# Row stage with a guest: stores ahead of loads on the DMA queue, all pieces ahead of the forward products on TensorE

## The chip, the cores and the metric

One core of a Trainium2 chip runs the whole program. The metric is the device time of one execution in microseconds (us). Before the change three executions gave 7992.25, 7993.77 and 7997.16 us; the median is 7993.77 us.

## The reference

Two state-space image layers follow each other on x of shape (8, 96, 48, 48). The change lies in the first layer, in the scans along image rows:

```python
x_2d = silu(conv3x3(x_ssm) + conv_b)                 # depthwise, 192 channels
def sel(xs): return (xs @ W_sB, xs @ W_sC, softplus(xs @ W_sd + b_sd))
x_row = transpose(x_2d, (0, 2, 3, 1)).reshape(b * H, W, D_INNER)
B1, C1, d1 = sel(x_row)
# per token: h = exp(dt * A) * h + dt * B * x ;  y = sum over 16 states of h * C ;  + x * D
y1 = scan_dir(x_row, A, B1, C1, d1, D, False)
y2 = scan_dir(x_row, A, B1, C1, d1, D, True)
# the same along columns (y3, y4), then merge, gate, project; then a second layer with one long scan
```

## The kernel before

The program is a row of stages, each a function of its own: `bidir_block("row")` with a guest, `bidir_block("col")`, merge, a second projection, one long scan, a norm. Only the first is touched. It ends near 2,700 us of the span.

**Row stage.** The work is cut into 48 tiles of 8 image rows x 48 tokens. A tile takes two steps, one for each half of 96 of the 192 channels: the *even* step (h = 0) and the *odd* step (h = 1). In each step
- TensorE (PE) makes 12 *pieces* (`fill`, L864 and L870): six of exp's argument (decay), six of the input (drive), into two PSUM banks by turns. A piece waits until ScalarE (ACT) has evicted the one two before it.
- ACT evicts each piece (L944, L947) into `decay[h]` and `drive[h]`.
- VectorE (DVE) scans forwards into `ahead` (L986), of which there is one buffer, and then backwards in place (L992).
- PE sums over the 16 states: three *forward products* from `ahead` (`reduce` with d = 0, L884), made in the next step, and three *backward products* (d = 1), made one step later still. The forward scan of a step waits until the forward products of the step before are done (`summed[0]`), since they read the same `ahead`.
- ACT copies both results to `y_sb` (L927), and SyncE's queue (SP) stores them. `y_sb` has two buffers, so a copy waits for the store of the tile two before.

**Guest.** In the same steps the `Projection` object makes what later tiles need, three tiles ahead of the scans: convolution of three 128-token parts (`convolve`, L529; *part 0, 1, 2*), silu, transpose, the product with W_sC (L562), the products with W_sd and W_sB (*second share*, L570; parts 0, 1, 2), softplus, and a record of bf16 pieces in DRAM, `rec`. Its methods `tensor(pe, s, n)` and `scalar(act, s, n)` are called after piece n of every step and hold a hand-written table: which work belongs behind which n in an even and an odd step. On DVE it puts `rest` (L660) before the forward scan and `rec` low parts (L673) between the scans of an even step, and two operations on `vals` (L667, L669) between the scans of an odd step. These wait for ACT: `rest` for the high parts of `rec` (L631), the low parts for the middle ones (L636, *mid*, which stands behind the silu and its two table loads), `vals` for the logarithm (L626).

**Queue.** SP issues every DMA in the order of the code and blocks on each wait. Per tile: 1 load of C and 34 loads of one tile from `rec` (L783 to L799), the guest's image load (L499), its stores of activation and C (L503 to L507), its store of `rec` (L513), six y stores (L812). The loop on each engine holds two tiles (four steps).

Of the kernel before, what the change touches and what calls it, by code (L numbers as in the profile page):

```python
# [32 lines left out]
DI = 2 * CM  # L33
HD = DI // 2
NS = 16
# [16 lines left out]
TAPS = 9  # L52
# [371 lines left out]
class Projection:  # L424
# [107 lines left out]

    def tensor(self, pe, s, n):
        cur = s.at(0)
        if not cur:
            return
        S, place, trip = cur
        g = 2 * trip + place // 2
        if place % 2 == 0:
            if n == 3:  # L540
# [7 lines left out]
        else:  # L548
# [4 lines left out]
            if n == 5:  # L553
# [10 lines left out]
            if n in (8, 11):  # L564
                if n == 11:
                    pe.wait_ge(self.c_copied, g + 1)
                for sub in (0, 1) if n == 8 else (2,):
                    for h in range(2):
                        rows = HD + 1 - h
                        mm = pe.matmul(self.bank[:, sub // 2, sub % 2 * 256:sub % 2 * 256 + DI + NS], self.x_cm[0:rows, h, sub * 128:sub * 128 + 128],  # L570
                                       self.w_sel[0:rows, h, :], start=(h == 0), stop=(h == 1))
                if n == 11:
                    mm.then_inc(self.sel_ready, 1)

    def scalar(self, act, s, n):
# [12 lines left out]
        if cur and cur[1] % 2 == 1:  # L588
# [7 lines left out]
            if n == 6:  # L596
# [5 lines left out]
            if n == 9:  # L602
# [6 lines left out]
        if old and old[1] % 2 == 0:  # L609
            g = 2 * old[2] + old[1] // 2  # L610
            if n == 0:
# [5 lines left out]
            if n == 1:  # L617
# [6 lines left out]
            if n == 2:  # L624
                act.wait_ge(self.sp_step, 4 * g + 3)
                act.activation(self.mag[:], self.mag[:], ACT.Ln, bias=1.0).then_inc(self.sp_step, 1)  # L626
            if n == 9:
# [4 lines left out]
        if old and old[1] % 2 == 1:  # L632
# [4 lines left out]
            if n == 9:  # L637
# [38 lines left out]
def bidir_block(nc, ctx, tag, kind, a_log, consts, scratch, first_dir, operands, project=None):  # L676
# [92 lines left out]
    def _(sp):  # L769
# [7 lines left out]
        def step(s):  # L777
            if at := s.at(LEAD):
# [21 lines left out]
            if guest:  # L800
                if at := s.at(0):
                    guest.sync_load(sp, *at)
                if at := s.at(1):
                    guest.sync_store_x(sp, *at)
                if at := s.at(2):
                    guest.sync_store_rec(sp, *at)
            if at := s.at(LEAD + 3):
                i, k, b = at
                for d in range(DIRS):
                    sp.wait_ge(y_copied[d], 2 * i + 2)  # L810
                    for a in range(SETS):
                        sp.dma_start(y_view(b, k, a)[:, :, (first_dir + d) * DI:(first_dir + d + 1) * DI],  # L812
                                     y_sb[k % 2][d][:, a, :]).then_inc(y_stored[k % 2], 16)
# [29 lines left out]
    def _(pe):  # L843
# [45 lines left out]
        def step(s):  # L889
# [6 lines left out]
            for n in range(FILLS):  # L896
# [1084 lines left out]
```

## Time and profile before

| what | value |
|---|---|
| median of three executions | 7993.77 us |
| profiled execution, its own time | 8000.34 us |
| its span | 7998.5 us |
| busy PE / DVE / ACT / POOL over the span | 73% / 77% / 58% / 24% |
| busy PE / DVE / ACT from 1,000 to 1,500 us (row stage) | 398 / 399 / 320 us of 500 |
| granted TensorE clock there | 0.84 |

The span is the time from the first to the last instruction of the profiled execution; 1.8 us lie around it. In a row of the time line there stand the start, the duration, the engine, the line, the operation, what it writes and reads, how many instructions are merged, and in brackets how long the engine sat idle before and whom it waited for. A clock of 1.00 is 2.4 GHz, 0.50 is 1.2 GHz.

### The profile page before, as it was taken

What the parts mean: (1) busy time and instruction counts of PE and PEld (TensorE: products, weight loads), DVE (VectorE), ACT (ScalarE), POOL (GpSimd) and SP (SyncE); (2) the same over time, 40 slices, a digit from 0 to 9 for tenths busy, and PEclk for the clock granted to TensorE, in tenths of its full rate; (3) what the DMA queues carried; (4) which work ended last, traced back from release to release, by engine and by line L of the source; (5) the groups of instructions that cost most, each with busy time, mean ns of one, the idle gap of its engine ahead of it and who ended that gap; (6) DMA issues with size and microseconds to landing.
All of it is one profiled execution on the core that took longest, in us unless ns stands there. A gap on an engine that the chain in (4) does not pass through costs nothing. (4 is left out here: it accounts for less than half of the span.)

```text
span 7998.5 us, 178227 instructions
## 1 busy us (share of the span) xinstructions
PE 5845.8 (73%) x69896; PEld 3778.7 (47%) x69896; DVE 6150.1 (77%) x2272; ACT 4640.2 (58%) x6152; POOL 1905.3 (24%) x1025
## 2 busy tenths in 40 slices
PE   7877878878777466666666679989984555555587
PEld 5555555555555344444444445568871222222243
DVE  4887777888778799999999953323338999999754
ACT  5666666666666455555555521137765666666565
POOL 0000000000001288888888810001110000000001
PEclk7888888888888778787888889999996777777788
DMA  3333333333333233333333345523443333333354
GB/s 59 66 70 66 65 68 61 72 68 61 70 67 68 42 52 52 53 53 53 53 53 53 54 130 169 166 84 105 110 106 57 55 56 55 55 55 54 67 120 99
DMA packets 1156800, 584.36 MB, mean 73 GB/s; under 512 B 932336, under 2 KB 1109824, under 8 KB 1146880
## 3 DMA queue, kind: packets, MB, share of 16 engines
q1 hardware_dynamic: 1156096, 574.29, 36.3%
q8 instruction: 525, 8.60, 0.5%
q14 instruction: 179, 1.47, 0.1%
HBM read 363.16 MB, written 211.17 MB: 72 GB/s over the span
## 5 line engine op out<-in xcount | busy, mean ns | idle before, releaser
L835 POOL TENSOR_TENSOR c_diag<-col_c_raw,col_mask 128x96 f32<-128x96 f32 x192 | 1555.1, 8128 | 413.3 <-PE col_p_y L884 333.2
L986 DVE TENSOR_TENSOR_SCAN row_ahead<-row_decay,row_drive 128x4704 f32<-128x4704 f32 x96 | 956.1, 9960 | 144.1 <-ACT row_drive L947 144.1
L986 DVE TENSOR_TENSOR_SCAN col_ahead<-col_decay,col_drive 128x4704 f32<-128x4704 f32 x96 | 965.0, 10052 | 34.2 <-ACT col_drive L947 34.2
L1348 DVE TENSOR_TENSOR_SCAN seq_inputs<-seq_decay,seq_inputs 128x1568 f32<-128x1568 f32 x288 | 983.6, 3416 | 3.2
L992 DVE TENSOR_TENSOR_SCAN col_drive<-col_decay,col_drive 128x4704 f32<-128x4704 f32 x96 | 955.9, 9957 | 3.3
L992 DVE TENSOR_TENSOR_SCAN row_drive<-row_decay,row_drive 128x4704 f32<-128x4704 f32 x96 | 955.4, 9952 | 0.2
L947 ACT ACTIVATE col_drive<-col_p_fill 128x768 f32<-128x768 f32 x576 | 507.9, 924 | 567.7 <-PE col_p_fill L870 565.1
L529 PE MATMUL row_p_bank<-row_p_w_conv,row_p_x_var 96*128 96x192 f32 (+1 forms) x2592 | 651.6, 399 | 241.3 <-ACT row_p_x_var L584 218.8
L947 ACT ACTIVATE row_drive<-row_p_fill 128x768 f32<-128x768 f32 x576 | 526.5, 925 | 442.5 <-PE row_p_fill L870 436.6
L944 ACT ACTIVATE row_decay<-row_p_fill,row_neg_a 128x768 f32<-128x768 f32 x576 | 575.3, 1012 | 343.9 <-PE row_p_fill L864 335.2
L835 POOL TENSOR_TENSOR c_diag<-row_c_raw,row_mask 128x96 f32<-128x96 f32 x192 | 122.5, 669 | 2519.6 <-PE row_p_y L884 2432.5
L1287 ACT ACTIVATE seq_inputs<-seq_p_fill 128x768 f32<-128x768 f32 x576 | 528.2, 917 | 306.4 <-DVE seq_inputs L1348 158.8
L944 ACT ACTIVATE col_decay<-col_p_fill,col_neg_a 128x768 f32<-128x768 f32 x576 | 556.4, 1033 | 255.3 <-DVE col_drive L992 137.2
L884 PE MATMUL col_p_y<-col_ahead,c_diag 128*32 128x96 f32 x9216 | 457.9, 353 | 315.5 <-issue 171.1
L529 PEld LDWEIGHTS row_p_bank<-row_p_w_conv,row_p_x_var 96*128 96x128 f32 (+1 forms) x2592 | 509.8, 228 | 329.2 <-ACT row_p_x_var L584 237.4
L1290 ACT ACTIVATE seq_decay<-seq_decay 128x768 f32<-128x768 f32 x576 | 556.6, 966 | 181.9 <-DVE seq_decay L1329 172.9
L1184 PE MATMUL seq_p_fill<-u_rows,b_diag 48*128 48x96 bf16 x4608 | 242.2, 238 | 559.1 <-DVE seq_decay L1329 559.1
L1329 DVE TENSOR_TENSOR seq_decay<-seq_p_fill,seq_neg_a 128x768 f32<-128x768 f32 x576 | 520.9, 945 | 37.9 <-PE seq_p_fill L1178 25.2
L884 PE MATMUL col_p_y<-col_drive,c_diag 128*32 128x96 f32 x9216 | 459.0, 354 | 114.8 <-DVE col_drive L992 110.6
L884 PEld LDWEIGHTS col_p_y<-col_ahead,c_diag 128*32 128x32 f32 x9216 | 326.2, 136 | 374.1 <-issue 182.2
L1184 PEld LDWEIGHTS seq_p_fill<-u_rows,b_diag 48*128 48x128 bf16 x4608 | 140.2, 108 | 724.5 <-DVE seq_decay L1329 693.3
L884 PE MATMUL row_p_y<-row_ahead,c_diag 128*32 128x96 f32 x9216 | 456.0, 353 | 23.2 <-DVE row_ahead L986 12.1
(162 smaller groups left out, 9545.4 us busy)
## 6 DMA issues: line engine op xcount, KB each, us to landing
u_rows<-rec_dram SPq DMA_DIRECT2D x1152, 72.0 KB
merge_y_in<-y_dram SPq DMA_DIRECT2D x48, 1152.0 KB, 5.6
rec_dram<-row_p_rec SPq DMA_DIRECT2D x48, 972.0 KB, 5.4
dt_rows<-rec_dram SPq DMA_DIRECT2D x576, 72.0 KB
u_rows<-u_seq_dram SPq DMA_DIRECT2D x576, 72.0 KB
y_dram<-row_y_sb SPq DMA_DIRECT2D x288, 96.0 KB, 2.7
y_dram<-col_y_sb SPq DMA_DIRECT2D x288, 96.0 KB, 2.2
b_diag<-rec_dram SPq DMA_DIRECT2D x1536, 4.5 KB
```

The costliest lines, as they stand in the source:

```text
L529: mm = pe.matmul(self.bank[:, sub // 2, sub % 2 * 256:sub % 2 * 256 + DI], self.x_var[0:rows, dx, at:at + 128], self.w_conv[0:rows, tap, : ...
L835: c = pool.tensor_tensor(c_diag[k][:, j::4, j * SEQ:(j + 1) * SEQ], c_raw[k][:, j::4].unsqueeze(2).broadcast_to([128, STEPS // 4, SEQ]), m ...
L884: mm = pe.matmul(p_y[d][32 * col:32 * col + 32, one * HD:(one + 1) * HD], c_diag[par][:, t, :], state[:, :, 1 + t], start=(j == 0), stop=( ...
L944: act.activation(place_of(decay[h], group), pieces(p_fill[n % RING]), ACT.Exp, scale=neg_a[:, 0:1]).then_inc(decay_out, 1)
L947: act.activation(place_of(drive[h], group), pieces(p_fill[n % RING]), ACT.Copy).then_inc(drive_out, 1)
L986: dve.tensor_tensor_scan(flat(ahead[:]), flat(decay[h][:]), flat(drive[h][:]), 0.0, ALU.mult, ALU.add).then_inc(scanned[0], 1)
L992: dve.tensor_tensor_scan(flat(drive[h][:])[:, back], flat(decay[h][:])[:, back], flat(drive[h][:])[:, back], 0.0, ALU.mult, ALU.add).then_ ...
L1184: mm = pe.matmul(bank[:, half, t * HD:(t + 1) * HD], b_diag[par][k_rows, t0 + t, :], u_rows[par][k_rows, t0 + t, ch], start=True, stop=True)
L1287: act.activation(place_of(to, n), pieces(p_fill[n % RING]), ACT.Copy).then_inc(drive_out, 1)
L1290: act.activation(place_of(decay[h], n), place_of(decay[h], n), ACT.Exp).then_inc(decay_done, 1)
L1329: dve.tensor_tensor(dst, src, by, ALU.mult).then_inc(decay_out, 1)
L1348: v = dve.tensor_tensor_scan(tile, flat(decay[h][:, third * HD // 3:(third + 1) * HD // 3, :]), tile, 0.0, ALU.mult, ALU.add)
```

## The change

Three edits, all in the row stage.

1. SP: within a step the stores stand first, then the image load, then the y stores, then the loads of a tile. The guest's stores move by one tile (lag 2 and 3 in place of 1 and 2).
2. PE: the three forward products leave their places behind pieces 6, 7 and 8 and follow behind piece 11. The guest is called once more behind them (n = 12): in an even step with convolution part 1, in an odd one with the product for C and parts 0 and 1 of the second share. Part 2 of the second share moves behind piece 0 of the next even step.
3. ACT and PE: the table of n moves. In an even step the copies to `vals`, the magnitudes and the logarithm each come one n later, convolution part 0 starts at 4 in place of 3, and the high parts of `rec` at 11 in place of 9. In an odd step the transposes and the copy to `x_cm` come one later, the copies of C and the last `rec` copies at 11 in place of 9.

```diff
+    def select(self, pe, sub):
...
     def tensor(self, pe, s, n):
+        if old and old[1] % 2 == 0 and n == 0:
+            pe.wait_ge(self.c_copied, 2 * old[2] + old[1] // 2 + 1)
+            self.select(pe, 2).then_inc(self.sel_ready, 1)
-            if n in (3, 4, 5):
-                self.convolve(pe, 0, range(3 * (n - 3), 3 * (n - 2)))
-            if n in (9, 10, 11):
-                self.convolve(pe, 1, range(3 * (n - 9), 3 * (n - 8)))
+            if n in (4, 5, 6):
+                self.convolve(pe, 0, range(3 * (n - 4), 3 * (n - 3)))
+            if n == 12:
+                self.convolve(pe, 1, range(TAPS))
...
-            if n == 8:
+            if n == 12:
                 pe.wait_ge(self.x_cm_done, g + 1)
...
+                self.select(pe, 0)
+                self.select(pe, 1)
@@ SP
+            if guest:
+                if at := s.at(3):
+                    guest.sync_store_rec(sp, *at)
+                if at := s.at(2):
+                    guest.sync_store_x(sp, *at)
+                if at := s.at(0):
+                    guest.sync_load(sp, *at)
+            if at := s.at(LEAD + 3):
...
             if at := s.at(LEAD):
...
-            if guest:
-                if at := s.at(0):
-                    guest.sync_load(sp, *at)
-                if at := s.at(1):
-                    guest.sync_store_x(sp, *at)
-                if at := s.at(2):
-                    guest.sync_store_rec(sp, *at)
-            if at := s.at(LEAD + 3):
@@ PE
-                if fwd and n in (6, 7, 8):
-                    if n == 6 and fwd[1] % 2 == 0:
-                        pe.wait_ge(c_built, 2 * fwd[2] + fwd[1] // 2 + 1)
-                    reduce(fwd[0], fwd[1] % 2, fwd[1] // 2, 0, n - 6)
                 if guest:
                     guest.tensor(pe, s, n)
+            if fwd:
+                if fwd[1] % 2 == 0:
+                    pe.wait_ge(c_built, 2 * fwd[2] + fwd[1] // 2 + 1)
+                for one in range(SETS):
+                    reduce(fwd[0], fwd[1] % 2, fwd[1] // 2, 0, one)
+            if guest:
+                guest.tensor(pe, s, FILLS)
```

**PE at the end of an even step, before.** The rows are L870 = drive piece, L884 from `row_ahead` = forward product, L529 = convolution.

```order
L884 MATMUL row_p_y<-row_ahead,c_diag 32x96 [waits row_y_copied0,row_scanned0]
L884 MATMUL row_p_y<-row_ahead,c_diag 32x96 x15
L857 REGISTER_ALU
L870 MATMUL row_p_fill<-u_rows,b_diag 128x96 [waits row_decay_out]
L870 MATMUL row_p_fill<-u_rows,b_diag 128x96 x7
L884 MATMUL row_p_y<-row_ahead,c_diag 32x96 x16
L870 MATMUL row_p_fill<-u_rows,b_diag 128x96 [waits row_drive_out]
L870 MATMUL row_p_fill<-u_rows,b_diag 128x96 x7
L884 MATMUL row_p_y<-row_ahead,c_diag 32x96 x16
L870 MATMUL row_p_fill<-u_rows,b_diag 128x96 [waits row_drive_out]
L870 MATMUL row_p_fill<-u_rows,b_diag 128x96 x7
L529 MATMUL row_p_bank<-row_p_w_conv,row_p_x_var 128x192 x3
```

The same place with the change, down to the first piece of the odd step (L864):

```order
L870 MATMUL row_p_fill<-u_rows,b_diag 128x96 [waits row_drive_out]
L870 MATMUL row_p_fill<-u_rows,b_diag 128x96 x7
L870 MATMUL row_p_fill<-u_rows,b_diag 128x96 [waits row_drive_out]
L870 MATMUL row_p_fill<-u_rows,b_diag 128x96 x7
L870 MATMUL row_p_fill<-u_rows,b_diag 128x96 [waits row_drive_out]
L870 MATMUL row_p_fill<-u_rows,b_diag 128x96 x7
L877 REGISTER_ALU
L884 MATMUL row_p_y<-row_ahead,c_diag 32x96 [waits row_y_copied0,row_scanned0]
L884 MATMUL row_p_y<-row_ahead,c_diag 32x96 x47
L529 MATMUL row_p_bank<-row_p_w_conv,row_p_x_var 128x192 x9
L864 MATMUL row_p_fill<-dt_rows,row_spread 128x384 [waits row_drive_out]
```

The products now stand behind the last piece in one block, and the nine taps of part 1 between them and the next step's first piece.

**PE at the end of an odd step, over the loop's branch, before.** L562 is the product for C, L570 the second share.

```order
L562 MATMUL row_p_bank<-row_p_x_cm,row_p_w_c 16x384 [waits row_p_x_cm_done]
L562 MATMUL row_p_bank<-row_p_x_cm,row_p_w_c 16x384
L570 MATMUL row_p_bank<-row_p_w_sel,row_p_x_cm 128x208 x4
L870 MATMUL row_p_fill<-u_rows,b_diag 128x96 [waits row_drive_out]
L870 MATMUL row_p_fill<-u_rows,b_diag 128x96 x7
...
L570 MATMUL row_p_bank<-row_p_w_sel,row_p_x_cm 128x208 [waits row_p_c_copied]
L570 MATMUL row_p_bank<-row_p_w_sel,row_p_x_cm 128x208
L83 REGISTER_ALU
L83 COMPARE_AND_BRANCH
L864 MATMUL row_p_fill<-dt_rows,row_spread 128x384 [waits row_drive_out,row_loaded1]
```

With the change (lines shift: L570 is now the product for C, L536 the second share):

```order
L884 MATMUL row_p_y<-row_ahead,c_diag 32x96 [waits row_y_copied0,row_scanned0,row_c_built]
L884 MATMUL row_p_y<-row_ahead,c_diag 32x96 x47
L570 MATMUL row_p_bank<-row_p_x_cm,row_p_w_c 16x384 [waits row_p_x_cm_done]
L570 MATMUL row_p_bank<-row_p_x_cm,row_p_w_c 16x384
L536 MATMUL row_p_bank<-row_p_w_sel,row_p_x_cm 128x208 x4
L83 REGISTER_ALU
L83 COMPARE_AND_BRANCH
L864 MATMUL row_p_fill<-dt_rows,row_spread 128x384 [waits row_drive_out,row_loaded1]
L864 MATMUL row_p_fill<-dt_rows,row_spread 128x384
L536 MATMUL row_p_bank<-row_p_w_sel,row_p_x_cm 128x208 [waits row_p_c_copied]
```

The guest's last products leave the row of pieces and stand behind the forward products; the one that waits for the copy of C stands behind the next step's first piece.

**SP, one tile of the loop, with the change.** Before, the lines of the loads (L797 to L813 here) stood ahead of the image load (`row_p_xp`), and the y stores came last.

```order
L513 DMA rec_dram<-row_p_rec 128x3x1296
L503 DMA xact_dram<-row_p_x_cm 96x2x384
L505 DMA c_row_dram<-row_p_c_rows 16x8x48
L507 DMA c_col_dram<-row_p_c_cols 16x48x8
L499 DMA row_p_xp<-in_x 96x500
L790 DMA y_dram<-row_y_sb_0 16x8x192 x3
L790 DMA y_dram<-row_y_sb_1 16x8x192 x3
L797 DMA row_c_raw<-c_row_dram 128x48
L806 DMA dt_rows<-rec_dram 8x24x192 x3
L810 DMA u_rows<-rec_dram 8x24x192 x6
L813 DMA b_diag<-rec_dram 6x24x16 x8
```

The y stores come ahead of the tile's loads, and the image load, which waits for the guest's cut of the tile before, ahead of both.

## Rows read from the trace of the kernel before

**Rows 1.** The page's head.
```profile
span 7998.5 us, 178227 instructions
```
**Rows 2.** Time line of DVE, `rest` of the first and the last regular tile, 43 tiles apart.
```profile
171.60 1.41 DVE L660 TENSOR_TENSOR row_p_rest<-row_p_vals,row_p_rec 128x1200 f32<-128x1200 f32 x1 [1.30 <-ACT row_p_rec L631]
...
2524.12 1.41 DVE L660 TENSOR_TENSOR row_p_rest<-row_p_vals,row_p_rec 128x1200 f32<-128x1200 f32 x1 [4.22 <-ACT row_p_rec L631]
```
**Rows 3.** Time line of DVE, one tile, from an odd step's forward scan.
```profile
1292.24 9.96 DVE L986 TENSOR_TENSOR_SCAN row_ahead<-row_decay,row_drive 128x4704 f32<-128x4704 f32 x1 [2.66 <-ACT row_drive L947]
1303.83 0.76 DVE L667 SCALAR_TENSOR_TENSOR row_p_vals<-row_p_vals,row_p_mag 128x576 f32<-128x576 f32 x1 [1.63 <-ACT row_p_mag L626]
...
1305.30 9.95 DVE L992 TENSOR_TENSOR_SCAN row_drive<-row_decay,row_drive 128x4704 f32<-128x4704 f32 x1
1319.37 1.41 DVE L660 TENSOR_TENSOR row_p_rest<-row_p_vals,row_p_rec 128x1200 f32<-128x1200 f32 x1 [4.12 <-ACT row_p_rec L631]
1321.26 9.96 DVE L986 TENSOR_TENSOR_SCAN row_ahead<-row_decay,row_drive 128x4704 f32<-128x4704 f32 x1 [0.48 <-ACT row_drive L947]
1333.09 1.41 DVE L673 TENSOR_TENSOR row_p_rec<-row_p_rest,row_p_rec 128x1200 bf16<-128x1200 f32 x1 [1.86 <-ACT row_p_rec L636]
...
1347.11 9.96 DVE L986 TENSOR_TENSOR_SCAN row_ahead<-row_decay,row_drive 128x4704 f32<-128x4704 f32 x1 [2.75 <-ACT row_drive L947]
```
**Rows 4.** Waits from 200 to 2500 us: total us, times, longest.
```profile
PE row_p_bank L529 <- ACT row_p_x_var L584: 203.3, 42, 6.8
...
ACT row_y_sb L927 <- DMA y_dram<-row_y_sb: 135.1, 41, 5.3
...
PE row_p_fill L864 <- issue: 53.4, 21, 3.3
```
**Rows 5.** Time line of ACT in the same tile.
```profile
1292.43 1.04 ACT L944 ACTIVATE row_decay<-row_p_fill,row_neg_a 128x768 f32<-128x768 f32 x1 [0.27 <-PE row_p_fill L864]
...
1299.69 0.41 ACT L927 ACTIVATE row_y_sb<-row_p_y 128x288 f32<-128x288 f32 x1 [4.24 <-DMA y_dram<-row_y_sb]
...
1303.13 0.67 ACT L626 ACTIVATE row_p_mag<-row_p_mag 128x576 f32<-128x576 f32 x1
...
1331.85 1.20 ACT L636 ACTIVATE row_p_rec<-row_p_rest 128x1200 bf16<-128x1200 f32 x1
1332.96 1.90 ACT L944 ACTIVATE row_decay<-row_p_fill,row_neg_a 128x768 f32<-128x768 f32 x2
...
1335.53 0.79 ACT L601 ACTIVATE row_p_x_cm<-row_p_bank 96x768 f32<-96x768 f32 x1
...
1345.26 1.64 ACT L947 ACTIVATE row_drive<-row_p_fill 128x768 f32<-128x768 f32 x2
```
**Rows 6.** Time line of PE in the same tile.
```profile
1303.28 2.29 PE L529 MATMUL row_p_bank<-row_p_w_conv,row_p_x_var 96*128 96x192 f32 x6 [5.91 <-ACT row_p_x_var L584]
...
1317.25 1.24 PE L529 MATMUL row_p_bank<-row_p_w_conv,row_p_x_var 96*128 96x192 f32 x6
...
1321.33 0.34 PE L864 MATMUL row_p_fill<-dt_rows,row_spread 24*128 24x384 bf16 x2
...
1329.35 1.57 PE L884 MATMUL row_p_y<-row_drive,c_diag 128*32 128x96 f32 x32
...
1339.55 1.47 PE L562 MATMUL row_p_bank<-row_p_x_cm,row_p_w_c 96*16 96x384 f32 x4
1340.95 1.68 PE L570 MATMUL row_p_bank<-row_p_w_sel,row_p_x_cm 97*128 97x208 f32 x8
```
**Rows 7.** Time line of SP's queue in the same tile.
```profile
1292.19 5.85 SPq L812 DMA_DIRECT2D y_dram<-row_y_sb  x6
...
1315.68 7.23 SPq L799 DMA_DIRECT2D b_diag<-rec_dram  x8
```
**Rows 8.** Stretches of 2 us: busy PE, PEld, DVE, ACT, POOL; granted clock; DMA.
```profile
1280.00:1282.00 2.00, 2.00 (x52) 1.52 (x44) 2.00 (x1) 1.99 (x4) 0.00 (x0) 0.52 0.04 8
...
1284.00:1286.00 2.00, 2.00 (x28) 0.94 (x20) 2.00 (x1) 0.75 (x2) 0.00 (x0) 1.00 0.00 0
```

More of the change, by code:

```diff
@@ L531, in convolve @@
         return mm
-    def tensor(self, pe, s, n):
[L534 to L540, printed above, removed]
+    def select(self, pe, sub):
+        for h in range(2):
+            rows = HD + 1 - h
+            mm = pe.matmul(self.bank[:, sub // 2, sub % 2 * 256:sub % 2 * 256 + DI + NS], self.x_cm[0:rows, h, sub * 128:sub * 128 + 128],
+                           self.w_sel[0:rows, h, :], start=(h == 0), stop=(h == 1))
+        return mm
+    def tensor(self, pe, s, n):
+        cur, old = s.at(0), s.at(2)
+        if old and old[1] % 2 == 0 and n == 0:
+            pe.wait_ge(self.c_copied, 2 * old[2] + old[1] // 2 + 1)
+            self.select(pe, 2).then_inc(self.sel_ready, 1)
+        if cur and cur[1] % 2 == 0:
+            g = 2 * cur[2] + cur[1] // 2
+            if n == 4:
                 pe.wait_ge(self.x_cut, g + 1)
@@ L543, in tensor @@
                     pe.wait_ge(self.sel_copied, g)
-            if n in (3, 4, 5):
-                self.convolve(pe, 0, range(3 * (n - 3), 3 * (n - 2)))
-            if n in (9, 10, 11):
-                self.convolve(pe, 1, range(3 * (n - 9), 3 * (n - 8)))
-        else:
+            if n in (4, 5, 6):
+                self.convolve(pe, 0, range(3 * (n - 4), 3 * (n - 3)))
+            if n == 12:
+                self.convolve(pe, 1, range(TAPS))
+        if cur and cur[1] % 2 == 1:
+            g = 2 * cur[2] + cur[1] // 2
             if n in (0, 1, 2):
@@ L552, in tensor @@
                     mm.then_inc(self.conv_ready, 1)
-            if n == 5:
+            if n == 6:
                 pe.wait_ge(self.silu_done, g + 1)
@@ L563, in tensor @@
                 mm.then_inc(self.c_ready, 1)
[L564 to L573, printed above, removed]
+                self.select(pe, 0)
+                self.select(pe, 1)
     def scalar(self, act, s, n):
@@ L595, in scalar @@
                 act.preload_act_table_set("natural_log_exp_and_others")
-            if n == 6:
+            if n == 7:
                 act.wait_ge(self.tr_ready, g + 1)
@@ L601, in scalar @@
                 act.activation(self.x_cm[0:HD], self.bank[0:HD, :, 0:CH], ACT.Copy).then_inc(self.x_cm_done, 1)
-            if n == 9:
+            if n == 11:
                 act.wait_ge(self.c_ready, g + 1)
@@ L610, in scalar @@
             g = 2 * old[2] + old[1] // 2
-            if n == 0:
+            if n == 1:
                 act.wait_ge(self.sel_ready, g + 1)
@@ L623, in scalar @@
                 act.activation(self.mag[:], self.mag[:], ACT.Exp, scale=-1.0).then_inc(self.sp_step, 1)
-            if n == 2:
+            if n == 3:
                 act.wait_ge(self.sp_step, 4 * g + 3)
                 act.activation(self.mag[:], self.mag[:], ACT.Ln, bias=1.0).then_inc(self.sp_step, 1)
-            if n == 9:
+            if n == 11:
                 act.wait_ge(self.u_done, g + 1)
@@ L636, in scalar @@
                 act.activation(self.rec[:, :, REC:2 * REC], self.rest[:], ACT.Copy).then_inc(self.mid_done, 1)
-            if n == 9:
+            if n == 11:
                 act.wait_ge(self.lo_done, g + 1)
@@ L777, in step @@
         def step(s):
+            if guest:
[6 more added lines that the diff above has]
+            if at := s.at(LEAD + 3):
+                i, k, b = at
+                for d in range(DIRS):
+                    sp.wait_ge(y_copied[d], 2 * i + 2)
+                    for a in range(SETS):
+                        sp.dma_start(y_view(b, k, a)[:, :, (first_dir + d) * DI:(first_dir + d + 1) * DI],
+                                     y_sb[k % 2][d][:, a, :]).then_inc(y_stored[k % 2], 16)
             if at := s.at(LEAD):
```

8 lines of the change are left out of this document (1 added, 7 removed).

## The prediction

> **What bounds the kernel now.** I read the waits of the row stage first, then the time lines of DVE, PE, ACT and SP over one tile, then the granted clock. The change touches the row stage alone, so the page's shares over the whole span [rows 1] say little. The stage is regular: `rest` comes once per tile, first at 171.60 and last at 2524.12 us with 43 tiles between [rows 2], so a tile takes (2524.12 - 171.60) / 43 = 54.71 us. Of this DVE's four scans and four guest operations fill 4 x 9.95 + 2 x 1.41 + 2 x 0.76 = 44.1 us; DVE is the busiest engine and still idles 10 us per tile.
>
> Where it idles shows what holds it [rows 3]. From the odd step's forward scan (1292.24) to the even one's (1321.26) are 29.0 us. In it DVE waits 1.6 us for the logarithm and 4.1 us for the high parts of `rec`: ACT is late there. ACT is late because its copy of the last tile's y stood 4.24 us for the y store [rows 5], which SP had only begun to issue at 1292.19 [rows 7]; behind that copy stand the cuts of the image, so PE waits 5.9 us with its convolution [rows 6] and restarts at the low clock (2.29 us for three taps against 1.24). These waits come with every tile: 135.1 us in 41 times on ACT, 203.3 us in 42 on PE [rows 4]. From the even scan to the next odd one (1347.11) are 25.85 us, with 1.9 us of waiting for *mid* and 2.75 us for the last drive piece [rows 3]. So the stage is a ring PE - ACT - DVE, not one full engine.
>
> **The change, even step (odd scan to even scan, now 29.0 us).** Let 0 be the odd forward scan's start, which is also the end of the forward products before it.
> - PE now first does the product for C and parts 0 and 1 of the second share: 1339.55 to 1342.63 = 3.1 us [rows 6], then the first piece at 3.0 and its eviction at about 3.4 (an estimate: 0.4 us from the start of a piece).
> - ACT then runs to the logarithm's end without a gap, if the y store has landed. The same work before: 1292.43 to 1299.69 less the wait of 4.24, 3.02 us; 1299.69 to the logarithm's end at 1303.80, 4.11 us; and one decay eviction more, as the logarithm moves behind it, 1.90 / 2 = 0.95 us [rows 5]. Sum 8.1, end at 11.5. Before it was 11.56: the 4.24 us saved pay for the later start.
> - DVE: two `vals` operations 1.47 (1303.83 to 1305.30), backward scan 9.95, `rest` 1.41 [rows 3]: the even scan starts at 24.3, if the high parts are there.
> - They are. After the logarithm ACT has two decay and six drive evictions, a copy of y and the high parts: 2 x 0.95 + 6 x 0.82 [rows 5] + 0.4 + 1.2 = 8.4. The pieces make it wait for a backward product and two thirds of a convolution, 1.57 + 2 x 1.24 = 4.05 us on PE [rows 6], of which the evictions hide more than half; so 21 to 22, and DVE's backward scan ends at 22.9. The forward products follow the last piece (18.8) with 3 x 1.53 = 4.6 and end at 23.4, also earlier. So DVE sets the end: **24.3 us** in place of 29.0.
>
> **Odd step (even scan to odd scan, now 25.85 us).** Let 0 be the even forward scan's start; PE finished its products at -0.9.
> - The nine taps of part 1 now come before the odd step's first piece: 3 x 1.2 = 3.6, so this piece is at 2.7; before, it was at 0.07 (1321.33). From that piece to *mid*'s end the order is unchanged: 1331.85 + 1.20 - 1321.33 = 11.7 us [rows 5, 6]. *Mid* ends at 14.4, where it ended at 11.8. Here the change costs 2.6 us.
> - DVE: low parts 1.33, backward scan 9.95: it ends at 25.7.
> - PE and ACT: after *mid* two decay evictions, two drive, `x_cm`, one drive, the copy of y, two drive come before the last drive: 1.9 + 5 x 0.82 + 0.8 + 0.4 = 7.2 [rows 5], so the last eviction begins at 21.5, its piece about 0.9 earlier, at 20.6; three products add 4.6 to 4.9, so 25.5. The product for C and the second share (3.1 us), which stood in this row before, are gone from it.
> - Both branches tie at **25.8 us**: no gain here.
>
> **Loop branch.** PE stood 53.4 us in 21 times at the first piece for nothing that shows [rows 4], 2.5 us once in two tiles. Nothing covers it where it now stands; at worst all of it shifts the even step: +1.25 us per tile. At best PE's sequencer passes the branch while the second share runs, and it costs nothing. I take the worst: it is what the row shows.
>
> **What costs nothing, and its cover.** SP: the y store is now wanted a whole tile after its issue. The image load waits for the cut of the tile before, which ends near 8.6 in the even step (the 11.5 above less four operations of ACT, some 2.9); y stores and 34 loads, 1292.19 to 1322.91 = 30.7 us [rows 7], then end near 40, and the first piece that needs them comes at 50.1 + 3.0 = 53. The cover is 13 us; without it each us late is a us per tile. Guest stores come a tile later in the queue's order, but in time only some us, and the next overwrite is most of a tile away. The start of the stage shifts by about 1 us once. Behind the last guest tile DVE scans without a gap already.
>
> **Sum.** 24.3 + 25.8 + 1.25 = 51.4 us per tile against 54.71; 3.3 x 43 = 142 us. Against the profiled execution (span 7998.5, own time 8000.34) that is 7858; the median of the runs stands 6.6 us lower, so I forecast **7852 us**. The sum's own bounds: branch hidden and ties a little better, 50.0 per tile, -203 (7791); every hand-over 0.2 us slower and part of a block at the low clock, 53.0, -74 (7920).
>
> **The clock, where it speaks against the change.** With the products taken out, the last drive pieces leave PE mostly idle for 4 to 8 us, and the clock will drop there: before, after idling in the odd step, it was 0.52 in the stretch 1280 to 1282, while products ran, and 1.00 from 1284 on [rows 8]. Three products (4.6 us) therefore lift it, and now exactly three products stand between the idle pieces and the guest's block. So I price the block at the full clock. The Trainium skill, page "TensorE: Matmul & The Clock Gate", section "HAM oscillation — how this bites in real kernels", says that bursts of matmuls parted by waits can each start at the throttled clock, every time round; by that rule the block would run slow in every step and the result would be the slower rival below. The trace bears this out only where a convolution itself came first after the wait (2.29 us for three taps) [rows 6].
>
> **Rivals.**
> 1. *Slower: the guest's block runs at the low clock in each step.* Part 1 and the first third of part 2 take 2.29 / 1.24 of their time, + 4 x 1.05 = 4.2; the product for C and the second share + 0.85 x 3.1 = 2.6 [rows 6]; 6.8 us per tile, all in the ring. 51.4 + 6.8 = 58.2, +150 us: 8144. It decides from 3.3 us per tile, about part 1 alone. For it: the long idle ahead. Against: the three products between. Chance 0.09.
> 2. *No change: part 1 alone is slow (+3.2) or a new wait of that size takes the y store's place*, for one in the queue. Tile 54.6, 7990. Chance 0.05.
> 3. *Smaller gain*, 53.0 to 54.2 per tile: 7920 to 7972, about 7940. Chance 0.14.
> 4. *Larger gain*: the branch is hidden and the logarithm or *mid* comes early enough that DVE nearly fills, 48.5 to 50 per tile, about 7760. DVE's own work of 44.1 is the floor. Chance 0.10.
> 5. *It does not do what it says*: the loads come late, and the y store's wait returns as a wait of PE for its rows. The 13 us of cover speak against it; I count it with 2.
>
> **How the numbers follow.** The forecast has 0.62, with 7790 to 7920. The range takes in rival 3's nearer part and half of rival 4: 7765 to 7945. Faster by over 0.2% (16 us, about what a measurement of this kernel can tell): 0.62 + 0.14 + 0.10 = 0.86; within: 0.05; slower: 0.09.
>
> **What would show it.** ACT's wait for the y store gone and PE's wait for the image cut down to a us or so; odd scan to even scan 24 to 27 us with DVE working through to `rest`; even scan to odd scan 25 to 27 us, with DVE's wait for *mid* grown from 1.9 to about 4.5 us. It is wrong if part 1 or the second share take twice their time, if PE waits for loads, or if the odd step grows by over 3 us.

## The result, and the profile after

The changed kernel takes 7743.08 us (median of three executions, 7730.89 to 7748.56) against 7993.77 us: ratio 0.9683, 95% interval 0.9661 to 0.9705. That is 251 us less; 142 were predicted, and the time lies 22 us below the range. The page's head and the first and the last regular `rest` on VectorE's time line:

```profile
span 7729.1 us, 178243 instructions
```
```profile
155.69 1.38 DVE L660 TENSOR_TENSOR row_p_rest<-row_p_vals,row_p_rec 128x1200 f32<-128x1200 f32 x1
...
2264.94 1.38 DVE L660 TENSOR_TENSOR row_p_rest<-row_p_vals,row_p_rec 128x1200 f32<-128x1200 f32 x1
```

A tile now takes (2264.94 - 155.69) / 43 = 49.05 us; it was 54.71 [rows 2]. That is 5.66 x 43 = 243 us. The first regular tile comes 15.9 us earlier. Together 259 of the 269 us by which the spans differ [rows 1]. Of the other 10, 2 lie between the last regular `rest` and the stage's last scan (2686.24 before, 2425.05 after), and 8 in the later stages, which were not changed.

VectorE over one tile, from an odd step's forward scan with the loop's branch ahead of it and from one without it:

```profile
1212.84 9.96 DVE L989 TENSOR_TENSOR_SCAN row_ahead<-row_decay,row_drive 128x4704 f32<-128x4704 f32 x1
...
1236.84 9.96 DVE L989 TENSOR_TENSOR_SCAN row_ahead<-row_decay,row_drive 128x4704 f32<-128x4704 f32 x1
1251.58 1.41 DVE L673 TENSOR_TENSOR row_p_rec<-row_p_rest,row_p_rec 128x1200 bf16<-128x1200 f32 x1 [4.79 <-ACT row_p_rec L636]
...
1262.78 9.93 DVE L989 TENSOR_TENSOR_SCAN row_ahead<-row_decay,row_drive 128x4704 f32<-128x4704 f32 x1
1273.40 0.76 DVE L667 SCALAR_TENSOR_TENSOR row_p_vals<-row_p_vals,row_p_mag 128x576 f32<-128x576 f32 x1 [0.69 <-ACT row_p_mag L626]
...
1284.74 1.38 DVE L660 TENSOR_TENSOR row_p_rest<-row_p_vals,row_p_rec 128x1200 f32<-128x1200 f32 x1
1286.04 9.95 DVE L989 TENSOR_TENSOR_SCAN row_ahead<-row_decay,row_drive 128x4704 f32<-128x4704 f32 x1
```

Against [rows 3], `rest` no longer waits, the logarithm is waited for 0.7 us in place of 1.6, and the one long wait left is that for mid, 4.79 us. The even step (odd to even forward scan) is 1286.04 - 1262.78 = 23.3 us here, the odd step 25.9. The means over the 43 tiles, used below throughout: **even 23.63, odd 25.42**; before 29.00 and 25.71.

TensorE around the two hand-overs of that tile:

```profile
1215.83 0.34 PE L864 MATMUL row_p_fill<-dt_rows,row_spread 24*128 24x384 bf16 x2 [0.40 <-issue]
...
1232.41 4.35 PE L884 MATMUL row_p_y<-row_ahead,c_diag 128*32 128x96 f32 x96
1236.69 3.20 PE L529 MATMUL row_p_bank<-row_p_w_conv,row_p_x_var 96*128 96x192 f32 x18
1239.82 0.33 PE L864 MATMUL row_p_fill<-dt_rows,row_spread 24*128 24x384 bf16 x2
...
1257.89 4.39 PE L884 MATMUL row_p_y<-row_ahead,c_diag 128*32 128x96 f32 x96
1262.07 1.47 PE L570 MATMUL row_p_bank<-row_p_x_cm,row_p_w_c 96*16 96x384 f32 x4
1263.47 1.68 PE L536 MATMUL row_p_bank<-row_p_w_sel,row_p_x_cm 97*128 97x208 f32 x8
1265.08 0.33 PE L864 MATMUL row_p_fill<-dt_rows,row_spread 24*128 24x384 bf16 x2
```

The nine taps of part 1 take 3.20 us and the product for C 1.47: the guest's block runs at full clock, and the odd step's first piece comes 3.0 us behind the scan at 1236.84, the even one's 2.3 us behind the scan at 1262.78. Over the tiles the means are 2.3 us for the odd one, and for the even one 2.5 without the branch and 2.8 with it. Four stretches follow: the forward products of the even step's end; the last pieces, the forward products and the guest's block of the odd step's end. The columns are the stretch, its length, TensorE's busy time with its count, the granted clock, the share of DMA and GB/s:

```profile
1232.00:1236.00 4.00, 3.86 (x92) 1.00 0.69 79
1256.00:1258.00 2.00, 1.04 (x20) 0.50 0.00 0
1258.00:1262.00 4.00, 4.00 (x96) 0.60 0.00 0
1262.00:1266.00 4.00, 4.00 (x26) 1.00 0.00 0
```

At the odd step's end the products begin low (1.2 GHz) and the block behind them has 2.4 GHz, as argued from [rows 8]. At the even step's end the clock had not dropped at all, so nothing had to be lifted ahead of part 1. The Trainium skill, page "TensorE: Matmul & The Clock Gate", section "HAM oscillation — how this bites in real kernels", says that bursts of matmuls parted by waits can each start throttled; the trace agrees for the odd step's pieces and products (0.50 and 0.60) and not for the block (1.00).

The waits from 200 to 2500 us that answer to [rows 4] and to the terms of the sum:

```profile
DVE row_p_rec L673 <- ACT row_p_rec L636: 177.0, 43, 4.8
...
DVE row_p_vals L667 <- ACT row_p_mag L626: 43.0, 42, 1.5
...
PEld row_p_bank L529 <- ACT row_p_x_var L584: 15.8, 42, 0.4
...
PE row_p_fill L864 <- issue: 6.5, 20, 0.7
...
DVE row_ahead L989 <- PE row_p_y L884: 5.7, 14, 0.7
...
PE row_p_fill L864 <- DMA b_diag<-rec_dram: 2.5, 1, 2.5
```

ScalarE's wait for the y store (135.1) is gone from the list, TensorE's 203.3 for the image cut are 15.8 of weight loads, and the 53.4 behind the branch are 6.5. TensorE waited for its rows once. The queue over a tile:

```profile
1270.80 0.35 SPq L499 DMA_DIRECT2D row_p_xp<-in_x  x1
1271.40 5.35 SPq L790 DMA_DIRECT2D y_dram<-row_y_sb  x6
1276.84 0.53 SPq L797 DMA_DIRECT2D row_c_raw<-c_row_dram  x1
...
1294.43 7.17 SPq L813 DMA_DIRECT2D b_diag<-rec_dram  x8
```

The loads follow from 1276.84 and the last is issued by 1294.43 + 7.17 = 1301.6, 38.8 us behind the odd scan (predicted near 40); its first reader comes a tile after 1265.08. The cover was 13 us in the prediction and is 12.5.

### The profile page after: what moved, and what is told of

Read it like the earlier page. It is cut to its first block and busy times, and to the rows that moved or that the text cites. A ratio compares the mean times of both kernels' runs of the same rounds, so it can differ in the third digit from the quotient of the medians.

```text
span 7729.1 us, 178243 instructions
## 1 busy us (share of the span) xinstructions
PE 5650.6 (73%) x69896; PEld 3756.5 (49%) x69896; DVE 6138.8 (79%) x2272; ACT 4557.8 (59%) x6152; POOL 1907.2 (25%) x1025
## 3 DMA queue, kind: packets, MB, share of 16 engines
q14 instruction: 179, 1.47, 0.1%
## 5 line engine op out<-in xcount | busy, mean ns | idle before, releaser
L884 PE MATMUL col_p_y<-col_drive,c_diag 128*32 128x96 f32 x9216 | 458.5, 354 | 398.1 <-DVE col_drive L995 397.2
L884 PEld LDWEIGHTS col_p_y<-col_drive,c_diag 128*32 128x32 f32 x9216 | 328.3, 138 | 512.6 <-DVE col_drive L995 382.5
L1332 DVE TENSOR_TENSOR seq_decay<-seq_p_fill,seq_neg_a 128x768 f32<-128x768 f32 x576 | 521.0, 945 | 38.1 <-PE seq_p_fill L1181 25.4
L950 ACT ACTIVATE row_drive<-row_p_fill 128x768 f32<-128x768 f32 x576 | 495.7, 933 | 88.7 <-PE row_p_fill L870 88.3
L529 PE MATMUL row_p_bank<-row_p_w_conv,row_p_x_var 96*128 96x192 f32 (+1 forms) x2592 | 524.5, 347 | 31.2 <-DVE row_p_w_conv L651 22.7
L950 ACT ACTIVATE col_drive<-col_p_fill 128x768 f32<-128x768 f32 x576 | 482.4, 937 | 8.7 <-PE col_p_fill L870 5.9
L529 PEld LDWEIGHTS row_p_bank<-row_p_w_conv,row_p_x_var 96*128 96x128 f32 (+1 forms) x2592 | 429.6, 196 | 105.3 <-issue 81.2
L884 PE MATMUL row_p_y<-row_drive,c_diag 128*32 128x96 f32 x9216 | 454.8, 352 | 29.7 <-DVE row_drive L995 29.7
L870 PE MATMUL row_p_fill<-u_rows,b_diag 48*128 48x96 bf16 x4608 | 222.0, 231 | 339.8 <-ACT row_drive L950 198.8
```

The costliest lines, as they stand in the source:

```text
L884: mm = pe.matmul(p_y[d][32 * col:32 * col + 32, one * HD:(one + 1) * HD], c_diag[par][:, t, :], state[:, :, 1 + t], start=(j == 0), stop=( ...
L950: act.activation(place_of(drive[h], group), pieces(p_fill[n % RING]), ACT.Copy).then_inc(drive_out, 1)
L1332: dve.tensor_tensor(dst, src, by, ALU.mult).then_inc(decay_out, 1)
```

## The experiments

Eleven kernels; each is compared with the kernel before on the same chip, whose median was 7991 to 7996 us.

**1. The queue's new order alone** (the kernel before with the SP part of the change; TensorE and ScalarE untouched).

```diff
+            if guest:
+                if at := s.at(3):
+                    guest.sync_store_rec(sp, *at)
...
+            if at := s.at(LEAD + 3):
...
             if at := s.at(LEAD):
```

> The kernel before with the new order of SP's queue alone; PE and ACT keep their old tables. Theory (the y store's wait was the larger part): ACT's 4.2 us wait for the y store goes, odd scan to even scan falls from 29.0 to about 25, even to odd stays at 25.7, so about 50.7 per tile against 54.7, some 170 us less than before. It also shows the loop's branch again: PE's wait for nothing at the first piece stays near 2.5 us once in two tiles. Rival (the order on PE is the larger part): the stall moves to PE's convolution, the tile stays above 53 us and the time within 75 us of before.

Measured: 7752.75 us, ratio 0.9704 (0.9678 to 0.9730). Even step 23.95, odd 25.32: a tile of 49.27. So the queue alone gives nearly the whole gain, 240 us where I expected some 170. ScalarE's wait for y is gone; the branch still costs (wait 57.3 us in 21 times, even step 23.03 without it and 24.92 with it).

**2. TensorE's and ScalarE's edits alone** (the changed kernel with the old order and lags of the queue).

```diff
             if at := s.at(LEAD):
...
+            if guest:
+                if at := s.at(0):
+                    guest.sync_load(sp, *at)
...
+            if at := s.at(LEAD + 3):
```

> The changed kernel with the old order of SP's queue. Theory: ACT waits again for the y store, about 4 to 5 us from the copy of y in each even step, the logarithm ends near 15.5 after the odd scan's start, and DVE's backward scan waits for it: odd to even 27.5 to 28.5, even to odd 25.4, 53 to 54 per tile, 40 to 90 us less than before. Rival: the new PE order gains its part alone, since the piece work has slack; then odd to even stays below 25.5 and the time is within 100 us of the changed kernel.

Measured: 8025.08 us, ratio 1.0036 (1.0025 to 1.0048): a little slower than before, where I had expected 40 to 90 us less. Even step 29.86, odd 25.69. ScalarE waits for the y store longer than ever:

```profile
ACT row_y_sb L930 <- DMA y_dram<-row_y_sb: 252.0, 41, 7.0
```

6.1 us each time against 3.3 before [rows 4]. The edits lengthen the wait themselves: they put the product for C and ScalarE's copies of C at the end of the odd step, and in the old order the store of C, which waits for these copies, stands ahead of the y stores:

```profile
1295.17 9.96 DVE L989 TENSOR_TENSOR_SCAN row_ahead<-row_decay,row_drive 128x4704 f32<-128x4704 f32 x1 [0.38 <-PE row_p_y L884]
...
1297.84 0.33 SPq L505 DMA_DIRECT2D c_row_dram<-row_p_c_rows  x1
...
1299.67 5.54 SPq L812 DMA_DIRECT2D y_dram<-row_y_sb  x6
```

The store of C comes 2.7 us behind the odd scan, where it came 1.9 us ahead of it (1290.35 in the rows of experiments 3 and 4, against 1292.24 [rows 3]), and the y stores 4.5 us behind it, where they began with it [rows 7].

**3 and 4. Which part of the queue's order?** The kernel before with only the y stores moved to the front of a step, and with only the guest's stores (with their new lags) and its image load moved there:

```diff
@@ y stores only (sp_y)
+            if at := s.at(LEAD + 3):
+                i, k, b = at
...
             if at := s.at(LEAD):
@@ guest only (sp_guest)
+            if guest:
+                if at := s.at(3):
+                    guest.sync_store_rec(sp, *at)
...
             if at := s.at(LEAD):
```

> The kernel before with one edit: within a step of the queue only the y stores move to the front; the guest's image load and its stores stay where they were, behind the loads of a tile, with their old lags. My theory, the y store stood behind the store of the record and its wait, and nothing else of the queue's order matters: ScalarE's wait for the y store (135 us in 41 times) is gone, odd to even scan is about 24 us in place of 29.0, even to odd stays 25 to 26, and the kernel is within 30 us of the whole new order alone (7753). Rival, the guest's earlier image load and stores matter too: over 60 us of the gain of the whole order is missing, so above 7815.

> The kernel before with the other half: the guest's stores (with the new lags) and its image load move to the front, the y stores stay last, behind the 34 loads. Theory, what held the y store was the wait of the record's store ahead of it, not the loads: the y stores then come about 40 us into a tile, ten or more ahead of the copy that needs them, ScalarE's wait is gone and the kernel is within 40 us of 7753. Rival, the 34 loads ahead of the y stores hold them as much (about 30 us): ScalarE keeps a wait of 2 us or more in each tile and the kernel is at 7850 or above.

Measured: 7760.05 (0.9705, 0.9688 to 0.9721) and 7759.72 (0.9703, 0.9687 to 0.9719), even steps 23.82 and 23.93: either half gives all of it but some 7 us (7752.75 for the whole order), and the rival with the 34 loads fell. In the queue's time line of the kernel before, the rows ahead of the y stores of [rows 7], and then of the two kernels the y stores and what they follow:

```profile
1281.70 0.36 SPq L503 DMA_DIRECT2D xact_dram<-row_p_x_cm  x1
1290.35 0.33 SPq L505 DMA_DIRECT2D c_row_dram<-row_p_c_rows  x1
1290.77 0.38 SPq L507 DMA_DIRECT2D c_col_dram<-row_p_c_cols  x1
1291.48 0.41 SPq L513 DMA_DIRECT2D rec_dram<-row_p_rec  x1
```
```profile
1281.12 0.41 SPq L513 DMA_DIRECT2D rec_dram<-row_p_rec  x1
1281.78 5.79 SPq L783 DMA_DIRECT2D y_dram<-row_y_sb  x6
```
```profile
1255.77 9.16 SPq L806 DMA_DIRECT2D b_diag<-rec_dram  x8
1265.56 4.41 SPq L812 DMA_DIRECT2D y_dram<-row_y_sb  x6
1281.23 0.45 SPq L513 DMA_DIRECT2D rec_dram<-row_p_rec  x1
```

The wait in the queue of before stands ahead of the store of C (1282 to 1290), whose data ScalarE makes at the end of the odd step; my expectation put it on the record's store behind it. And with only the y stores moved they still follow the record directly. Which tile's y goes out there tells why the wait is gone nonetheless: counted by ScalarE's copies, four per tile, the y that goes out at 1292.19 before had its last copy at 1228.73, so it lay finished for 63 us, and the copy that reuses its buffer stands at 1295.45. With y alone at the front of a step, at the same lag, it is the next tile's y that goes out at this turn: last copied at 1274.00, stored at 1281.78, 8 us. With the guest's stores at the front it is 44 us (1221.42 to 1265.56) and the reuse comes at 1285.30; in the changed kernel 15 us (1256.21 to 1271.40), the reuse at 1316.63. So the disease was a finished store that took its turn a tile late, behind stores that were not finished; the number of loads ahead of it didn't matter (with the guest's stores in front, all 34 still stand ahead of y).

**5. The branch.** The changed kernel with part 2 of the second share back at the end of the odd step, so that a wait (for the copies of C) stands right ahead of the loop's branch again.

```diff
-        if old and old[1] % 2 == 0 and n == 0:
-            pe.wait_ge(self.c_copied, 2 * old[2] + old[1] // 2 + 1)
-            self.select(pe, 2).then_inc(self.sel_ready, 1)
...
                 self.select(pe, 1)
+                pe.wait_ge(self.c_copied, g + 1)
+                self.select(pe, 2).then_inc(self.sel_ready, 1)
```

> The changed kernel with part 2 of the second share put back at the end of the odd step, ahead of the loop's branch, where it waits for the copy of C. Theory (the branch is cheap now because nothing that waits stands right ahead of it, so PE's sequencer passes it while the engine still works): at the branch PE waits 2 to 3 us again, odd to even grows by about 2.5 us more in steps at the branch than in the others, where it grows by 0.5 to 1; about 2 us per tile, 80 us more than the changed kernel. Rival (the branch is hidden by the products or the code's place, whatever stands ahead of it): steps at the branch and others grow alike, by under 1 us, at most 40 us more.

Measured: 7828.78 us (0.9795, 0.9778 to 0.9811), 86 us more than the changed kernel. Even step 24.24 without the branch and 27.26 with it. TensorE's row behind the branch, and the sum of such waits:

```profile
1256.77 2.45 PE L536 MATMUL row_p_bank<-row_p_w_sel,row_p_x_cm 97*128 97x208 f32 x12
1262.30 0.82 PE L863 MATMUL row_p_fill<-dt_rows,row_spread 24*128 24x384 bf16 x4 [3.08 <-issue]
```
```profile
PE row_p_fill L863 <- issue: 61.6, 21, 3.2
```

2.9 us in each second tile, where the changed kernel has 0.3. Not all of the 86 us is the branch: the even step grows by 0.7 us where there is none, as the tile's first piece now stands behind part 2 and its wait. What the branch adds is (27.26 - 24.24) - (23.75 - 23.52) = 2.8 us in each second tile, some 60 us. The Trainium skill, page "Runtime: NRT & Kernel Launch", section "Instruction fetch mechanics", says that a taken branch out of the current window must fetch its target before execution goes on; the trace agrees in so far as the stall of 2.9 us stands right behind the branch; no row shows the fetch itself. In the changed kernel the branch costs 0.3 us. My reading, which the experiment bears out, is that TensorE's sequencer there reaches the branch while the 3.2 us of the guest's block still run, as the block doesn't have to wait.

**6. The forward products.** The changed kernel with only the forward products back behind pieces 6, 7 and 8; the guest's block stays at the end.

```diff
+                if fwd and n in (6, 7, 8):
+                    if n == 6 and fwd[1] % 2 == 0:
+                        pe.wait_ge(c_built, 2 * fwd[2] + fwd[1] // 2 + 1)
+                    reduce(fwd[0], fwd[1] % 2, fwd[1] // 2, 0, n - 6)
...
-            if fwd:
...
-                for one in range(SETS):
-                    reduce(fwd[0], fwd[1] % 2, fwd[1] // 2, 0, one)
```

> The changed kernel with the three forward products put back behind pieces 6, 7 and 8; the guest keeps its new places. Theory (in the odd step PE's row of pieces, products and part 1 is a chain, and the products cost the same wherever they stand in it): the last piece comes about 3 us later in each step, but the step's tail is 4.4 us shorter; odd to even grows to about 25.5, since the high parts of rec come later, even to odd falls to about 23; the tile is 48.5 to 49.5, within 25 us of the changed kernel. Rival (products behind the pieces are what gained): the tile goes back above 51, 85 us or more over the changed kernel.

Measured: 7645.38 us (0.9562, 0.9546 to 0.9578), 98 us *less* than the changed kernel. Odd step 22.39 in place of 25.42, even 24.67 in place of 23.63. My theory fell, and the rival with it (I expected 25 us either way, or 85 more): the most visible edit of the change costs 98 us. Behind piece 11 the products push part 1, and with it the odd step's first piece, to 3.0 us behind the scan in the tile shown (2.3 on the mean); without them TensorE goes from the last piece to part 1 at once, as in the rows of experiment 9, and the odd step's first piece comes 0.6 us ahead of the scan.

**7 and 8. The odd step.** The changed kernel with mid's copy behind piece 0 in place of 3 (mid_early), and with part 1 behind pieces 7, 8 and 9 in place of the end (conv1_in):

```diff
@@ mid_early, the middle copy in the odd step
-            if n == 3:
+            if n == 0:
@@ conv1_in
-            if n == 12:
-                self.convolve(pe, 1, range(TAPS))
+            if n in (7, 8, 9):
+                self.convolve(pe, 1, range(3 * (n - 7), 3 * (n - 6)))
```

> The changed kernel with one edit: ScalarE's middle copy of the record (mid) moves from behind piece 3 to behind piece 0 of the odd step. My theory: the odd step is a tie of VectorE's branch (through mid) and of the branch of pieces and forward products, as predicted; so VectorE's wait for mid (4.1 us in each tile) falls to under 2 us, but the step from even scan to odd scan falls by 0.3 to 1.2 us only, from 25.4 to 24.2 to 25.1, and what VectorE gains it waits for the products. The kernel is 10 to 50 us under the changed one (7743), some 7710. Rival, mid alone sets the odd step: the step falls by 2.5 us or more, to 23 or less, and the kernel to 7640 or less.

> The changed kernel with convolution part 1 of the even step taken from behind the forward products and put behind pieces 7, 8 and 9, three taps each; the forward products stay behind piece 11. Theory, part 1 ahead of the odd step's first piece is what costs the odd step: the step from even scan to odd scan falls by 2 to 3 us, to about 22.9; the step from odd to even scan grows by 0.5 to 2 us, as the last pieces wait for the convolution; the kernel is 20 to 90 us under the changed one, some 7690. Rival, the place of the forward products costs the odd step and not part 1: the odd step stays within 0.7 us of 25.4, and the kernel is not faster than the changed one.

Measured: 7683.35 (0.9615, 0.9599 to 0.9631) and 7688.20 (0.9624, 0.9608 to 0.9640). With mid early the wait for it is gone and the products take its place:

```profile
1264.31 9.95 DVE L995 TENSOR_TENSOR_SCAN row_drive<-row_decay,row_drive 128x4704 f32<-128x4704 f32 x1
1277.09 9.96 DVE L989 TENSOR_TENSOR_SCAN row_ahead<-row_decay,row_drive 128x4704 f32<-128x4704 f32 x1 [2.83 <-PE row_p_y L884]
```

VectorE gave up 4.1 us and took up 2.9; the odd step fell by 1.4, to 23.98, a little more than I expected; perhaps the copy had also held ScalarE's evictions, which no run tests. So the odd step is two branches that nearly tie, as predicted. With part 1 inside, the odd step falls by 2.15 (to 23.27) and the even one grows by 0.7: 2.15 of the 2.6 us that the prediction charged to part 1 in front of the first piece come back, and VectorE's wait for mid falls from 4.1 us to 1.7 (71.0 in 43 times). (Its first scan comes at 115.8, 6 us late; why was not looked into.)

**9 and 10. Both at once, and one more.** Experiment 6 with mid behind piece 0 (fwd_mid), and that with the high parts behind piece 8 in place of 11 (fwd_mid_hi).

```diff
@@ fwd_mid, beside the edit of experiment 6
-            if n == 3:
+            if n == 0:
                 act.wait_ge(self.rest_done, g + 1)
@@ fwd_mid_hi, beside that
-            if n == 11:
+            if n == 8:
                 act.wait_ge(self.u_done, g + 1)
```

> The changed kernel with the forward products back behind pieces 6, 7 and 8 (the run before gave 7645 so) and, in addition, mid behind piece 0 of the odd step. Theory, with the products out of the way VectorE's branch sets the odd step: its wait for mid (1.25 us) goes and the step from even to odd scan falls from 22.4 to 21.2 to 21.8; the kernel is 25 to 60 us under 7645, some 7600, the fastest so far. Rival, the odd step there is set by the last pieces of TensorE and ScalarE: no change within 15 us of 7645.

> The fastest run so far (forward products behind pieces 6, 7 and 8, mid behind piece 0; 7589) with ScalarE's high parts of the record behind piece 8 in place of 11 of the even step. VectorE waited there 1.0 us in one tile and 2.6 in the other for them. Theory, this wait is a matter of ScalarE's order: it goes, the last drive evictions come at most 0.8 us later, odd to even scan falls by 0.5 to 1.5 us from 24.4, and the kernel is 20 to 60 us under 7589, some 7550. Rival, the last pieces set the even scan as soon as the high parts do: no change within 15 us.

Measured: **7589.02 us** (0.9496, 0.9479 to 0.9512), the fastest of all, 154 us below the changed kernel; and 7605.75 (0.9515, 0.9499 to 0.9531), no gain, where I expected 20 to 60 us: the wait for the high parts goes, the even step falls from 24.37 to 23.30, the drive evictions come later, and the odd step grows from 21.34 to 22.75. In the fast one the odd step is VectorE's own work:

```profile
1206.31 9.95 DVE L988 TENSOR_TENSOR_SCAN row_ahead<-row_decay,row_drive 128x4704 f32<-128x4704 f32 x1
1216.18 1.51 DVE L673 TENSOR_TENSOR row_p_rec<-row_p_rest,row_p_rec 128x1200 bf16<-128x1200 f32 x1
1217.61 10.12 DVE L994 TENSOR_TENSOR_SCAN row_drive<-row_decay,row_drive 128x4704 f32<-128x4704 f32 x1
1227.65 10.05 DVE L988 TENSOR_TENSOR_SCAN row_ahead<-row_decay,row_drive 128x4704 f32<-128x4704 f32 x1
```

and TensorE passes from the last piece to part 1, and to the odd step's first piece 0.5 us ahead of the scan at 1206.31:

```profile
1202.38 0.34 PE L870 MATMUL row_p_fill<-u_rows,b_diag 48*128 48x96 bf16 x8 [0.84 <-ACT row_drive L949]
1202.65 3.20 PE L529 MATMUL row_p_bank<-row_p_w_conv,row_p_x_var 96*128 96x192 f32 x18
1205.78 0.34 PE L864 MATMUL row_p_fill<-dt_rows,row_spread 24*128 24x384 bf16 x2
```

**11. The start of the stage.** The changed kernel with the copies to `vals`, the magnitudes and the logarithm one n earlier, as before the change.

```diff
-            if n == 1:
+            if n == 0:
...
-            if n == 2:
+            if n == 1:
...
-            if n == 3:
+            if n == 2:
```

> The changed kernel with ScalarE's copies to vals, magnitudes and logarithm back behind pieces 0, 1 and 2 of the even step, so that they again stand ahead of the cuts of the image. It tests where the 16 us at the start of the stage come from. Theory, they come from the image being cut ahead of the magnitudes, while VectorE has nothing yet: the first scan goes from 109.7 back to 113 us or later. Rival, they come from the queue's order alone: the first scan stays within 1.5 us of 109.7. In the steady tile the logarithm comes earlier by one eviction and the cuts later by as much as the logarithm's group; the step from odd to even scan stays within 0.7 us of 23.6.

Measured: 7767.15 us (0.9721, 0.9705 to 0.9738), 24 more than the changed kernel. The first scan starts at 115.23 in place of 109.70, as expected: while the guest works alone, the image is cut behind the magnitudes and each convolution waits 3.10 us for it in place of 1.32. In the steady tile VectorE hardly waits for the logarithm (7.6 us in 21 times against 43.0 in 42), the even step stays at 23.57 and the odd one takes 0.6 us more.

## Why the prediction was wrong

The sign, the place and the clock were right; the size was too small by 109 us; the trace places 99 in the tile and 16 at the start, together 115, and the medians differ by 6 less. Step by step:

- **Even step: 24.3 predicted, 23.52 measured without the branch.** The order of its events was right: VectorE sets its end, `rest` waits for nothing, the high parts are there. Mis-sized was the first piece, put at 3.0 us behind the scan; it comes at 2.3 (1265.08 - 1262.78), since I set the end of the forward products equal to the scan's start, and in the tile shown they end 0.7 us ahead of it, mid being the later of the two branches. The logarithm's end moves with it, to 10.6 (1273.36 - 1262.78) against 11.5. On the mean of the tiles without the branch the first piece comes at 2.5.
- **Loop branch: +1.25 us per tile predicted, 0.1 measured.** The even step is 23.75 with it and 23.52 without, once in two tiles. This is the step that failed: of the two ends I named I took the worst, because the row of before showed it. But that row was measured with a wait right ahead of the branch [rows 4], and the change takes this wait away. Experiment 5 puts it back, and 2.8 us per branch return. The term was worth 1.15 x 43 = 49 us; with these 49 us the time would have been 7792, inside the range.
- **Odd step: 25.8 predicted, 25.42 measured**, with mid's wait at 4.1 us (177.0 / 43) where about 4.5 was expected. Mis-sized was part 1: 3.6 us in the sum, 3.20 in the rows, so that the first piece comes at 2.3 us on the mean in place of 2.7, and mid and the scan as much earlier. That the two branches nearly tie was right (experiment 7).
- **Sum:** (24.3 + 1.25 + 25.8) - 49.05 = 2.3 us per tile, x 43 = 99 us.
- **Start: "about 1 us once" predicted, 15.9 the other way measured.** I had not looked at the tiles ahead of the first scan, where the guest works alone and the image's cut is on the path. The first scan comes 10.25 us earlier (119.95 to 109.70); the other 5.7 us are the first tile behind it, which already runs at the new pace. Experiment 11 returns 5.5 us of the 10.25 (115.23), and the queue's order alone gives 3.4 (116.51); the last 1.3 were not taken apart.
- **Clock:** rival 1 fell; part 1 takes 3.20 to 3.26 us in every tile. The argument for it was right by half: the clock dropped and the products lifted it at the odd step's end alone, and ahead of part 1, the larger share of rival 1, it had stayed at 1.00. The products are not needed for it either: with them back in their old places (experiment 6) part 1 and the product for C take 3.20 and 1.46 us. TensorE waited for its rows once, 2.5 us: rivals 2 and 5 fell.
- **What happened is rival 4's mechanism** (branch hidden, logarithm a little earlier): 48.5 to 50 per tile, about 7760. It had 0.10, and the range stopped at 7765 on the argument that half of it may be left out.

What the sum per step didn't show is which edit earns the time. Three kernels take it apart, each with one group of edits more than the one before it. The queue alone is worth 240 us (7992.4 - 7752.8, experiment 1). The guest's new places on top of it are worth another 107 (7752.8 - 7645.4, experiment 6). The forward products' new place costs 98 of that (7743.1 - 7645.4). Most of the 107 lie in the odd step, which falls from 25.32 to 22.39 us while the even one grows from 23.95 to 24.67, and some 6 us of them at the start (first scan 116.51 to 110.56). The forecast's "no gain" in the odd step is thus a gain of 2.9 us and a loss of 3.0 that cancel. Which of the guest's moves shortens the odd step was not tested; what left its row of pieces are the product for C and the second share, 3.1 us by the prediction's count.

## What to carry to other kernels

In a queue that issues in order, list for each store how long its data have lain finished when its turn comes, and put the finished ones ahead of those that wait; moving one block of stores to the front of a step at the same lag also moves it a whole step earlier. Price a stall by what stands ahead of it in the new order, not by its size in the old one, and look at the lead-in of a pipeline apart from its steady tile. And take a change apart even when it wins: here one of its edits cost 98 us, and undoing it, with one copy moved, gave the fastest kernel.

## What the runs showed of the hardware that was not expected

A loop branch on TensorE's queue cost 2.9 us when part 2 of the second share, which waits for a semaphore, stood right ahead of it (61.6 us in 21 times), and 0.3 when 3.2 us of matmuls that did not have to wait did (6.5 in 20).

The three forward products take the same time at either level of the clock: 4.35 us at 1.00 (at 1232.41) and 4.39 us begun at 0.50 (at 1257.89), while three taps of the convolution take 1.24 and 2.29 [rows 6].

A convolution group can still fall to the low clock, tile after tile. In the fastest kernel, in a tile without the branch and in one with it,

```profile
1193.32 1.25 PE L529 MATMUL row_p_bank<-row_p_w_conv,row_p_x_var 96*128 96x192 f32 x6
...
1239.10 2.29 PE L529 MATMUL row_p_bank<-row_p_w_conv,row_p_x_var 96*128 96x192 f32 x6
```

three taps of part 0 take 1.25 and 2.29 us; the granted clock is 0.51 while the slow ones run (1239.10 to 1241.40). This happens in 17 of the 21 tiles behind the branch, and there the even step takes 25.4 us on the mean. In the other four the taps keep 1.24 to 1.25 us and the even step takes 23.7 to 24.5, so the clock, and not the 0.5 us of waiting behind the branch, is the larger part of the difference to the 23.62 of the tiles without one.
